# Three row blocks instead of four, and more column sums on VectorE, in a graph layer that streams its adjacency matrix

### What is the reference?

```python
def reference(x, adj, W):                       # x (8192, 64), adj (8192, 8192), W (64, 128), all f32
    h = jnp.maximum(_layernorm(x, axis=-1), 0.0)
    deg = jnp.sum(adj, axis=1, keepdims=True)
    nb_agg = adj @ h / jnp.maximum(deg, 1.0)
    return x + jax.nn.relu(jnp.concatenate([h, nb_agg], axis=1) @ W.T)
```

### Which lines change?

The blocks of 256 and 128 rows in the middle become one of 384 rows. Its 64 column tiles come in twelve loads of five tiles (1920 columns of a 2048-column slot) and one of four, so that the stream has 39 loads and not 38. In the first block VectorE adds loads 5 to 15 (before: nine of them, without 8 and 11), and TensorE sums only the first five by itself. In the new middle block VectorE adds all thirteen loads, and TensorE takes that block's degrees from the sum alone, ahead of the first load of the last block. The last block is loaded and added as before. The middle block of 384 rows is turned, projected and finished where the block of 128 rows was, between the first and second load of the last block.

```diff
-WIDTHS = (512, 256, 128, 128)
+WIDTHS = (512, 384, 128)
-LOADS = ((4,) * 16, (8,) * 8, (16,) * 4, (16, 12, 9, 7, 5, 4, 4, 3, 2, 2))
+LOADS = ((4,) * 16, (5,) * 12 + (4,), (16, 12, 9, 7, 5, 4, 4, 3, 2, 2))
-ADDED = tuple((0, k) for k in (5, 6, 7, 9, 10, 12, 13, 14, 15)) \
-    + tuple((1, k) for k in (0, 1, 2, 4, 5, 6)) \
-    + tuple((2, k) for k in (0, 1, 2)) \
-    + tuple((3, k) for k in (0, 1, 2, 3, 4, 5, 6))
+ADDED = tuple((0, k) for k in range(5, 16)) \
+    + tuple((1, k) for k in range(13)) \
+    + tuple((2, k) for k in (0, 1, 2, 3, 4, 5, 6))
 DEGREES = (
-    [((0, k), "load", k, 0, 4) for k in (0, 1, 2, 3, 4, 8, 11)] + [((1, 1), "sum", 15, 0, 4)],
-    [((1, 3), "load", 3, 0, 8), ((1, 7), "sum", 6, 0, 8), ((1, 7), "load", 7, 0, 8)],
-    [((2, 3), "sum", 2, 0, 16), ((2, 3), "load", 3, 0, 16)],
-    [((3, 0), "load", 0, 12, 16), ((3, 2), "sum", 1, 9, 12), ((3, 4), "sum", 3, 5, 9),
-     ((3, 9), "sum", 6, 0, 5), ((3, 9), "load", 7, 0, 3), ((3, 9), "load", 8, 0, 2), ((3, 9), "load", 9, 0, 2)],
+    [((0, k), "load", k, 0, 4) for k in (0, 1, 2, 3, 4)] + [((1, 1), "sum", 15, 0, 4)],
+    [((2, 0), "sum", 12, 0, 5)],
+    [((2, 0), "load", 0, 12, 16), ((2, 2), "sum", 1, 9, 12), ((2, 4), "sum", 3, 5, 9),
+     ((2, 9), "sum", 6, 0, 5), ((2, 9), "load", 7, 0, 3), ((2, 9), "load", 8, 0, 2), ((2, 9), "load", 9, 0, 2)],
 )
-TURN_AFTER = ((1, 2), (2, 0), None)
-TURN_AHEAD = (None, None, (3, 0))
-FINISH_AFTER = ((1, 3), (2, 1), (3, 0))
+TURN_AFTER = ((1, 2), None)
+TURN_AHEAD = (None, (2, 0))
+FINISH_AFTER = ((1, 3), (2, 0))
```

### What does the profiler show before the change?

The page is one execution under the profiler, slowest core; times in us unless marked ns, Lnnn a source line. Parts: engine busy times, 40 slices in busy tenths (PEclk is TensorE's granted clock), DMA queues, the critical chain, the costliest instruction groups (busy, mean ns, idle before and its releaser), DMA issues.

```text
span 119.2 us, 1821 instructions; the slowest of 8 cores (116.3 to 119.2 us)
## 1 busy us (share of the span) xinstructions
PE 83.5 (70%) x778; PEld 41.8 (35%) x778; DVE 71.3 (60%) x95; ACT 12.1 (10%) x23; POOL 1.3 (1%) x13
## 2 busy tenths in 40 slices
PE   0000003999999999776666786998489967998891
PEld 0000002124223322112111433754244956987770
DVE  0000758968959689999987067559540197037852
ACT  4000271130040320000000030000002000000000
POOL 4000000000000000000000000000000000000000
PEclk9999999999999999999999999999999999999999
DMA  3988999999999999999999999999999999999300
GB/s 88 267 266 272 327 338 313 355 319 346 338 335 322 355 341 344 322 355 352 346 333 341 344 344 324 357 335 346 338 344 330 346 352 306 315 282 312 131 18 11
DMA packets 6343, 36.09 MB, mean 303 GB/s; under 512 B 960, under 2 KB 1728, under 8 KB 2496
## 3 DMA queue, kind: packets, MB, share of 16 engines
q1 hardware_dynamic: 6192, 35.92, 90.9%
q10 hardware_dynamic: 144, 0.07, 0.2%
HBM read 35.72 MB, written 0.26 MB: 302 GB/s over the span
## 4 chain that ended last, share of the span: by engine, by line
DMA 58%; DVE 25%; PE 5%; ACT 4%; issue 3%; SPq 2%; DVEq 0%
DMA ring<-adj 48%; DMA x_sb<-x 10%; DVE h L262 4%; DVE acc L303 4%; DVE neg_mean L260 4%; PE agg L368 4%; DVE var L270 4%; DVE h L282 3%; ACT sq L205 3%; SPq L170 1%; PE quarters L385 1%; DVE rstd L277 1%; ACT std L210 1%; DVE corr L280 1%; DVE neg_mean L261 1%
## 5 line engine op out<-in xcount | busy, mean ns | idle before, releaser
L368 PE MATMUL agg<-ring,h 128*64 128x128 f32 (+2 forms) x512 | 62.0, 386 | 11.0 <-DMA ring<-adj 10.9
L368 PEld LDWEIGHTS agg<-ring,h 128*64 128x64 f32 x512 | 30.8, 137 | 43.3 <-issue 21.4
L303 DVE TENSOR_TENSOR acc<-acc,ring 128x2048 f32<-128x2048 f32 (+4 forms) x17 | 32.2, 1892 | 6.4 <-DMA ring<-adj 5.3
L303 DVE TENSOR_TENSOR acc<-ring 128x2048 f32<-128x2048 f32 (+1 forms) x4 | 8.6, 2157 | 12.0 <-DMA ring<-adj 12.0
L414 PE MATMUL h_tr<-ident,h 128*128 128x128 f32 x4 | 1.1, 428 | 19.7 <-DVE h L282 19.7
L385 PE MATMUL quarters<-ring,ones 128*32 128x512 f32 (+2 forms) x142 | 12.5, 454 | 0.9 <-DMA ring<-adj 0.9
L260 DVE TENSOR_REDUCE neg_mean<-x_sb 128x16 f32<-128x1024 f32 (+1 forms) x5 | 5.0, 998 | 12.5 <-DMA x_sb<-x 12.5
L233 ACT COPY quarters_sb<-quarters 128x128 f32<-128x128 f32 (+2 forms) x4 | 1.5, 372 | 66.3 <-PE quarters L385 66.3
L414 PEld LDWEIGHTS h_tr<-ident,h 128*128 128x128 f32 x4 | 0.7, 218 | 19.7 <-issue 19.7
L205 ACT ACTIVATE sq<-h 128x1024 f32<-128x1024 f32 (+1 forms) x5 | 4.4, 886 | 26.2 <-DVE h L262 26.2
L270 DVE TENSOR_REDUCE var<-sq 128x16 f32<-128x1024 f32 (+1 forms) x5 | 5.0, 1003 | 3.4 <-ACT sq L205 3.4
(11 more groups left out here) (31 smaller groups left out, 19.6 us busy)
## 6 DMA issues: line engine op xcount, KB each, us to landing
ring<-adj SPq DMA_DIRECT2D x29, 1024.0 KB, 28.7
x_sb<-x SPq DMA_DIRECT2D x1, 2048.0 KB, 11.7
ring<-adj SPq DMA_DIRECT2D x1, 768.0 KB, 34.1
ring<-adj SPq DMA_DIRECT2D x1, 576.0 KB, 33.4
ring<-adj SPq DMA_DIRECT2D x2, 256.0 KB, 23.3
ring<-adj SPq DMA_DIRECT2D x1, 448.0 KB, 31.2
ring<-adj SPq DMA_DIRECT2D x1, 320.0 KB, 29.7
ring<-adj SPq DMA_DIRECT2D x2, 128.0 KB, 16.0
```

What stands on the lines that cost most here:

```text
L303: nc.vector.tensor_tensor(acc[b][:, 0:width(i)], so_far, loaded(i), ALU.add).then_inc(loads_added, upto - counted[0])
L368: last = nc.tensor.matmul(agg[b][half * D:(half + 1) * D, 0:W], h[:, tile * D:(tile + 1) * D], loaded(i)[:, t * W:(t + 1) * W], start=(til ...
```

### How long did it take before?

| | |
|---|---|
| median of 3 runs | 120.53 us (120.5 to 120.86) |
| the profiled execution | 121.15 us, span of its slowest core 119.2 us (cores 116.3 to 119.2) |
| busy TensorE, VectorE, ScalarE | 83.5 us (70%), 71.3 us (60%), 12.1 us (10%) |
| moved by DMA | 36.09 MB, mean 303 GB/s |
| chain that ended last | DMA 58%, VectorE 25%, TensorE 5%, ScalarE 4% |
| a full load of 1024 KB | 28.7 us from issue to landing (median of 29) |

### What was expected?

The prediction took the adjacency stream to bound the kernel. It added 0.1 us for one more load and 0.1 us for VectorE's late finish to 120.53 us, giving 120.7 us, range 120.0 to 121.7.

### Did it help?

Change in run time: +0.86%.

The changed kernel took 121.83 us (median of 15), the kernel before 120.65 us (median of 15) beside it: ratio 1.0086, 95% interval 1.0056 to 1.0115. So it is slower, by about 1.0 us. Some executions are slower than others whatever the kernel, so every ratio and interval here is taken from the fast runs alone, while the two medians hold all fifteen. The profiled execution took 122.1 us, with a span of 120.0 us on its slowest core, core 4.

A forecast was written before the change was run, and what follows sets the result against it.

The forecast's parts named there:

- The stream and VectorE's load: Whole stream: VectorE's additions going from 21 to 28, some 15 us more, neither slow the transfers nor set their end.
- the late end of the first block: First block: its last addition ends near 70 us instead of 65.4, and VectorE catches up within a few loads.
- The 0.1 us that was put down for one more load: Stream: one more load adds perhaps 0.1 us to the kernel's time.
- VectorE at the seam: Ahead of the last block's third load: finishing three tiles instead of one leaves VectorE 0 to 0.2 us late.
- 1.5 us of VectorE's slack: Ahead of the last block's third load: VectorE waits 0.81 and 0.70 us for landings, which the longer finish uses up.
- The step that failed: Before the last block's additions: VectorE's finish starts up to 0.8 us later, after TensorE's longer turn and projection.
- the third landing, then 5.08 us of additions: Last block: its third load's landing at 109.51 us, then 5.08 us of VectorE additions, set the kernel's end.
- The rival on the other side: Middle stretch: shorter TensorE work frees slots earlier, stream ends a per cent of that stretch sooner, 120.0 us; faster 0.22.

### Why the prediction came out as it did

The forecast was 120.7 us against 120.53 us before, with a time within 0.3% as the likeliest outcome. The change made the kernel slower by 0.86% (interval 0.56 to 1.15%), some 1.0 us. Set on 120.53 us that is 121.6 us, inside the range of 120.0 to 121.7, but it was not the likeliest case, and the chain of work that cost the time was not in the forecast. That the range held it is in part luck.

**The stream and VectorE's load: as forecast.** It was said that VectorE's additions, 28 instead of 21, would not slow the transfers, and that the late end of the first block would be made up. From 12 to 100 us every core moved 337 to 339 GB/s before and 336 to 338 after, though VectorE was busy 13.3 us longer. The last load ahead of the last block landed at 99.81 us before and at 99.79 us after, on the mean of the eight cores. With the first block's additions put back as they were, the kernel took 1.0105 of the time before (1.0054 to 1.0157): nothing was won by it. The 0.1 us that was put down for one more load is too small to be seen beside the spread of these landings between cores (99.0 to 101.4 us after).

**VectorE at the seam: the right place, too small a size.** It was said that VectorE's finish of three tiles instead of one, ahead of the last block's additions, would use up 1.5 us of VectorE's slack, so that the additions behind the last block's third load would come 0 to 0.2 us late. The finish was counted as starting up to 0.8 us later and lasting 0.7 us longer. On the slowest cores of the two traces it starts 5.19 us behind the last landing of the rows ahead (106.63 against 101.44) and not 4.12 (105.30 against 101.18): 1.1 us later. From its start to the next addition pass 1.85 us (106.63 to 108.48), not 0.94: 0.9 us longer. Together that is 2.0 us against 1.5 us of slack. The additions behind the third load began 0.80 us after its landing (110.34 against 109.54), and 0.80 to 1.59 us over the eight cores; before it was 0.02 us on that kernel's slowest core (109.51 against 109.48) and at most 0.26 on six others.

**The step that failed.** The start of the finish was sized by the longer turn and projection alone. What stands ahead of these had moved too, and was put at nothing. Before, the degrees of the block at this place were closed ahead of aggregating its last load, so that ScalarE's copy of them was done when the last block began. After, they come from a sum of all thirteen loads. So the last landing is followed by an addition (1.76 us), the degree matmuls of the sum (1.48), and a wait for the copy (0.66), all in series, and TensorE aggregates the last block only behind all that and behind turning and projecting three tiles (0.83 and 0.86 us instead of 0.38 and 0.41). It begins 5.81 us behind the landing (107.25 against 101.44), before 4.29 (105.47 against 101.18).

**Whose delay it is.** The forecast followed VectorE's additions to the end: the third landing, then 5.08 us of additions. In the kernel before TensorE already waited for no more than the first two of these five; on its slowest core the last wait for VectorE ends at 112.12 us, well ahead of the last addition's end at 114.6. With VectorE's finish moved behind these additions they started at their landing again, and the ratio was 1.0075 (1.0041 to 1.0108); only 0.3 us of the stretch came back. What holds the end is TensorE's program order: once it has begun on the last block it has 0.18 us of waits left, against 0.68 before, so nearly all that it loses at the seam is lost.

**The main cause of the outcome** is this serial hand-off between the middle block and the last one. From the landing of the middle block's last load to VectorE's copy of the last block's sums the changed kernel takes 15.31 to 15.72 us on its eight cores, mean 15.43; the kernel before takes 13.59 to 14.74 us from the same point of the stream, mean 14.36. The 1.1 us between the means, each from one profiled execution, is as much as the whole loss. With the same loads, additions and matmuls, but the last block's first load aggregated beneath ScalarE's copy and VectorE's finish behind its additions, it is 14.44 us on three cores and 14.88 on the mean; the kernel then took 1.0037 of the time before (0.9996 to 1.0078), against 1.0104 (1.0055 to 1.0153) for the changed kernel on the same chip. Whether the 0.4% that remains is real stays open: its interval reaches down to no difference.

**The rival on the other side** was a stream that runs more evenly when TensorE has less to do. It did not appear: the rates are the same within 1 GB/s, and the last landing ahead of the last block came no earlier.

### What carries over to other kernels?

In this kernel, which its loads bound, work moved between engines in the middle of the stream cost nothing that could be measured, while the chain that it left at the last seam cost 1 us: follow what stands in series behind the last landing there, step by step through all engines, before taking any slack for it. A sum that spares TensorE matmuls closes only after the last load has landed and been added, so the copy, the turn and the projection of that block all start later. Putting the next block's first matmuls beneath the copy won back about two thirds of the loss here (0.67 of 1.04%); taking the last load of the block by itself shortened the chain in the trace, but its time (1.0062, 1.0024 to 1.0101) does not prove a gain. Ask which in-order engine has no waits left until the end, since that engine, and not the one whose wait looks longest, decides what a delay costs.

### What did the runs show of the hardware?

Degree matmuls whose weights are 32 columns wide overlap in groups of four here: the sum of five tiles took 1.48 us for its ten matmuls of 384 columns, the sum of four tiles 0.85 us for eight. The fifth tile cost 0.63 us, three quarters of what the first four took together.

TensorE's granted clock can fall in the middle of a kernel while TensorE is busy more than half of the time. With sixteen loads of four tiles for the middle block it went down to 0.50, the lower of its two levels, on five of the eight cores at the seam or just behind it, where the changed kernel kept 1.00 on all cores in both of its profiled executions. On core 4 of that run TensorE was busy 1.13 us of the 2 us from 98 to 100 us and 2.88 us of the 4 us from 100 to 104 us, and the clock fell at 104.7 us, when it was fully busy again. The 56 matmuls that followed took 4.35 and 4.94 us on two such cores instead of 3.28. The Trainium skill's page "TensorE: Matmul & The Clock Gate", section "Part 1: The HAM clock gate", gives the two levels as 1.2 and 2.4 GHz; the rows of 0.50 and 1.00 agree. That the shorter degree step of that run brought the fall about is not shown: core 1 of the kernel before lost the clock at the same place, at 100.5 us. What is shown is the price, 1.1 to 1.7 us on the 56 matmuls, more than the 0.63 us that the shorter step saved.
